# Re-timing the row sends, the routed weight loads and the last tile's products in a fused attention and mixture-of-experts block

## What was changed

The first group is ranked at tile 6 instead of 7, and sends begin in step 8 with three; no step has more than five. The routed weights come in four loads instead of two, of which the first two (experts 0 to 3 and 7 to 11) no longer wait for the last transposes of the softmax. ScalarE's splits wait for the load of their expert. In step 16 TensorE does the last tile's product with the values before it transposes tile 14's normalised rows. On VectorE the second shared sum comes behind the low part of the first pair's rows.

```diff
-LATE = 12
+LOADS = ((0, 4), (7, 12), (4, 7), (12, 16))
+LOAD_OF = {e: n for n, (first, end) in enumerate(LOADS) for e in range(first, end)}
...
-SENDS = {9: 4, 10: 4, 11: 4, 12: 4, 13: 5, 14: 5, 15: 6, 16: 3}
-RANKED_AT = (7, 10, 14)
+SENDS = {8: 3, 9: 4, 10: 4, 11: 5, 12: 4, 13: 4, 14: 4, 15: 4, 16: 4}
+RANKED_AT = (6, 10, 14)
...
             done(sp, "xlo", TILES - 1)
-            done(sp, "pT", B * UNITS - 1)
             sp.wait_ge(s_gb, 1)
-            load_routed(sp, 0, LATE, s_ld_w[0])
-            done(sp, "pv", TILES - 1)
-            load_routed(sp, LATE, E, s_ld_w[1])
+            for n, (first, end) in enumerate(LOADS):
+                if n == 2:
+                    done(sp, "pT", B * UNITS - 1)
+                if n == 3:
+                    done(sp, "pv", TILES - 1)
+                load_routed(sp, first, end, s_ld_w[n])
...
             def split_routed(e):
-                if e == 0:
-                    act.wait_ge(s_ld_w[0], 5 * 16)
-                if e == LATE:
-                    act.wait_ge(s_ld_w[1], 5 * 16)
+                act.wait_ge(s_ld_w[LOAD_OF[e]], 5 * 16)
                 done(act, "pv", TILES - 1)
...
                 for e in splits.get(n, []):
                     split_routed(e)
-            shared_out(UNITS_FIRST // SH - 1)
...
             x_lo_rows(0)
+            shared_out(UNITS_FIRST // SH - 1)
             for n in range(NPAIR + 1):
...
                 if s == LAST:
                     gate_up(1)
-                    transpose_back(s - 2)
                 t = s - 1
...
-                if 0 <= s - 2 and s < LAST:
+                if 0 <= s - 2:
                     transpose_back(s - 2)
```

More of the change, by code:

```diff
@@ L368, in adaln_block @@
         s_ld_wmod = [sem(f"ld_wmod{n}") for n in range(3)]
-        s_ld_s, s_ld_w = sem("ld_w_shared"), [sem(f"ld_w{n}") for n in range(2)]
+        s_ld_s, s_ld_w = sem("ld_w_shared"), [sem(f"ld_w{n}") for n in range(len(LOADS))]
         s_x = [sem(f"x_loaded{n}") for n in range(4)]
```

## The computation

```python
h = layernorm(x) * (1 + ca) + sa
x = x + ga * attention(h)               # layernorm, q/k/v of 256, causal softmax, o_proj, residual
h = layernorm(x) * (1 + cb) + sb
probs = softmax(h @ w_router)           # 16 experts
top_w, top_i = top_k(probs, 4)          # 4 per token, weights normalised to 1
g = silu(h @ we1[e]) * (h @ we3[e])     # routed experts, width 128
moe = sum over the 4 of top_w * (g @ we2[e])
shared = silu(h @ ws1) * (h @ ws3) @ ws2   # width 512
x = x + gb * (shared / 5 + moe * 4 / 5)
```

## Where the time went without the edit

| what | value |
|---|---|
| device time, median of 3 runs (lowest, highest) | 391.5 us (388.39, 392.74) |
| the profiled execution: its time, its span | 389.93 us, 388.1 us |
| busy, share of the span | PE 85%, DVE 70%, POOL 60%, ACT 52% |
| mean granted clock of TensorE | 0.942 of full speed |
| chain that ended last, by engine | PE 45%, POOL 24%, DVE 13%, issue 9%, DMA 4%, ACT 4% |
| largest lines of that chain | POOL xg_rows L637 15%; PE ps L1549, L1551, L1550 11% each |
| PE busy from 152.4 to 163.0 us (about step 15) | 9.16 of 10.60 us |

### Its profile

How to read it: one execution, slowest core, us unless ns; L and a number is a source line. 1 busy time by engine, 2 the same in 40 slices (tenths; PEclk the granted TensorE clock), 3 DMA queues, 4 the chain that set the end, 5 groups by cost and what they waited for, 6 DMA issues and landing times.

```text
span 388.1 us, 8218 instructions
## 1 busy us (share of the span) xinstructions
PE 330.2 (85%) x2360; PEld 308.3 (79%) x2360; DVE 271.8 (70%) x735; ACT 200.4 (52%) x436; POOL 231.8 (60%) x289
## 2 busy tenths in 40 slices
PE   3987999989688888699874299999999999999680
PEld 1777999889688888598674189999999999888570
DVE  1789988898887678726889646565656556348987
ACT  2456765665645644618636046666666666532210
POOL 1485776434888888857778106666666666732230
PEclk9989999999988999989988589999999999999996
DMA  6245600000111122599332345667666665249922
GB/s 225 101 143 185 179 27 16 14 15 17 61 62 61 63 77 78 184 335 351 115 117 97 85 109 162 190 185 202 182 191 191 189 189 166 104 145 414 403 94 81
DMA packets 54395, 56.36 MB, mean 145 GB/s; under 512 B 17265, under 2 KB 46705, under 8 KB 54353
## 3 DMA queue, kind: packets, MB, share of 16 engines
q1 hardware_dynamic: 46400, 34.21, 30.0%
q0 software_dynamic: 6864, 19.80, 13.7%
q10 hardware_dynamic: 1088, 1.84, 1.4%
HBM read 31.43 MB, written 24.40 MB: 144 GB/s over the span
## 4 chain that ended last, share of the span: by engine, by line
PE 45%; POOL 24%; DVE 13%; issue 9%; DMA 4%; ACT 4%; SPq 0%; POOLq 0%; DVEq 0%; ACTq 0%
POOL xg_rows L637 15%; PE ps L1549 11%; PE ps L1551 11%; PE ps L1550 11%; PE ps L1873 5%; POOL hrow L622 3%; DVE y_in L1314 2%; PE ps L1903 2%; POOL y_rows L666 2%; POOL rstd L596 2%; PE ps L1556 1%; DMA y_in<-y_rows 1%; DVE y_in L1320 1%; DMA cols<-in_L_c_dram 1%; DVE y_in L1327 1%
## 5 line engine op out<-in xcount | busy, mean ns | idle before, releaser
L666 POOL DMA_INDIRECT y_rows<-y_sb,aside x79 | 76.2, 965 | 52.3 <-ACT y_sb L933 39.2
L637 POOL DMA_INDIRECT xg_rows<-hrow,slot_u x64 | 69.1, 1080 | 18.4 <-issue 17.8
L1549 PE MATMUL ps<-rpool 128*128 128x256 f32 (+3 forms) x228 | 70.7, 310 | 3.4 <-DVE rpool L1062 2.3
L1551 PE MATMUL ps<-rpool 128*128 128x256 f32 (+3 forms) x228 | 67.4, 296 | 0.0
L1550 PE MATMUL ps<-rpool 128*128 128x256 f32 (+3 forms) x228 | 67.4, 296 | 0.0
L1549 PEld LDWEIGHTS ps<-rpool 128*128 128x128 f32 x228 | 45.6, 200 | 5.1 <-DVE rpool L1062 3.2
L1549 PE MATMUL ps<-w_hi_routed,xT_hi 128*128 x158 | 45.8, 290 | 2.2 <-DVE xT_lo L1479 2.2
L1550 PEld LDWEIGHTS ps<-rpool 128*128 128x128 f32 x228 | 45.5, 200 | 0.5
L1551 PEld LDWEIGHTS ps<-rpool 128*128 128x128 f32 x228 | 45.2, 198 | 0.6
L1551 PE MATMUL ps<-w_hi_routed,xT_lo 128*128 x158 | 45.3, 287 | 0.0
L1550 PE MATMUL ps<-w_lo_routed,xT_hi 128*128 x158 | 45.2, 286 | 0.0
(11 more groups left out here) (219 smaller groups left out, 968.9 us busy)
## 6 DMA issues: line engine op xcount, KB each, us to landing
xs<-xg_rows SPq DMA_DIRECT2D x79, 128.0 KB
y_in<-y_rows SPq DMA_DIRECT2D x8, 1024.0 KB, 13.4
w_raw_routed<-in_L_ffn_we_dram SPq DMA_DIRECT2D x4, 768.0 KB, 9.3
xg_rows<-empty SPq DMA_DIRECT2D x1, 2304.0 KB, 8.1
x_in<-in_L_attn_x_dram SPq DMA_DIRECT2D x16, 128.0 KB, 2.2
out_dram<-x SPq DMA_DIRECT2D x16, 128.0 KB, 1.9
wmod_sb<-in_L_wmod_dram ACTq DMA_DIRECT2D x3, 512.0 KB, 7.5
w_raw_routed<-in_L_ffn_we_dram SPq DMA_DIRECT2D x1, 1536.0 KB, 13.5
```

The lines of the kernel that those rows point to most:

```text
L637: nc.gpsimd.indirect_dma_start(out=xg, out_offset=bass.IndirectOffsetOnAxis(ap=slot_u[:, t, k:k + 1].bitcast(U32), axis=0), in_=hrow[:, t, ...
L666: nc.gpsimd.indirect_dma_start(out=yb, out_offset=bass.IndirectOffsetOnAxis(ap=dest[:, 2 * n + i:2 * n + i + 1].bitcast(U32), axis=0), in_ ...
L1549: nc.tensor.matmul(dst, w[0], x_[0], start=first, stop=False)
L1551: return nc.tensor.matmul(dst, w[1], x_[0], start=False, stop=last)
```

## On the chip

Slower: a run takes 1.3% more time than it did.

The change made the kernel slower. In ten runs each, the median went from 390.11 us (388.39 to 392.74) to 395.25 us (393.38 to 397.78), a ratio of 1.0131 with a 95% interval of 1.0098 to 1.0164. (The 391.5 us known at the time of the prediction are the median of the first three runs of the kernel before.)

What follows compares the result with a forecast made beforehand. From 94.7 us on GpSimd was taken to set the pace, its sends releasing the forty pairs. Gains of 3.8 + 3.4 = 7.2 us at most, less about 1.5 us, left about 6 us: 385.5 us, 8 in 10 between 380.5 and 390.5.

Steps and rivals of the forecast that it cites:

- the first three sends move into the idle 4.74 us of step 8: GpSimd, step 8: three sends fit into its idle wait for VectorE's statistics, 3 x 1.26 = 3.8 us.
- the end of its queue, at 219 us: VectorE before the pairs: it follows closely, having ended its queue 2.9 us before the first pair's subtraction.
- Three sends less on GpSimd's path, 3.8 us: GpSimd, steps 8 to 16: three sends go into step 8's idle time, 3.8 us; steps 9 to 16 carry 33, not 35.
- The break of 3.37 us before the last tile closes: GpSimd's wait for the last tile's statistics should close with the last products first and four sends in step 16; 3.4 us.
- TensorE leaves little room in step 15, 1.5 us off: TensorE, step 15: busy 9.16 of 10.6 us, little room for a shorter step; about 1.5 us taken off the gain.
- The way to slower, 396 us, by loads that stretch the sends: Steps 13 to 16: weight loads stretch sends from 0.96 to 1.43 us, VectorE's splits late; about 396 us; slower by over 1%: 0.07.
- The shared sum and the loads do little: Shared sum leaves VectorE's queue until after the first pair's subtraction; four loads mainly spare ScalarE waits that did not end last.

## Review

### Why the prediction was wrong

The forecast was 385.5 us, 6 us less than the 391.5 us known then; measured were 395.25 against 390.11 us, 5 us slower.

**The main cause.** Ranking the first group one step sooner put 2.2 us of counting on VectorE in front of the operation that makes the low part of the second sequence's value weights. TensorE waited 2.90 us for it instead of 0.66 us, its granted clock then fell from 1.00 to 0.50, and some 10 us of products ran at the lower level. Step 7, from one start of GpSimd's work to the next, grew from 10.17 to 17.53 us. With the early ranking alone in the kernel before, the kernel took 396.53 us (ratio 1.0202); with the early ranking and its sends taken out of the changed kernel, 388.32 us (0.9976). With the gap filled by 24 products that nobody uses, and the wait left as it was, the changed kernel took 390.44 us (0.9988); with the weight split moved ahead of the count, 389.28 us (0.9952). With the gap filled, step 7 took 13.01 us: 4.5 us of its growth were the clock.

The Trainium skill, in "TensorE: Matmul & The Clock Gate", Part 1: The HAM clock gate, says that the throttled clock is the default state and that activity releases it. The trace agrees with the two levels: 1.00 and 0.50 are the 2.4 and 1.2 GHz of the page. Of the release it shows no more than that the clock came back near 92 us, after TensorE had been busy without a break since 81.5 us.

**The step that failed: "the first three sends move into the idle 4.74 us of step 8".** The sends themselves fitted: step 8 took 8.56 us with them, and 8.37 us with the early ranking alone and no sends there. (Before it was 9.08 us, with the ranking's products still in it.) What failed is that this sum took the earlier destinations as free. It counted on GpSimd only, and had no term for the router's count, which has to come a step earlier on VectorE so that the sends can; what that cost was the 7.4 us of step 7. Of VectorE it looked at the end of its queue, at 219 us, not at what stood behind the moved operations at 78 us.

**Point by point.** *Three sends less on GpSimd's path, 3.8 us:* right as far as GpSimd goes; steps 9 to 15 carry 29 sends instead of 32 and took 64.30 instead of 68.00 us, 3.7 us less. That this meets the forecast is in part luck: with the early ranking alone and all 32 sends these steps already took 66.73 us, and 64.39 us with the new sends on top, so by these two profiles the sends account for 2.3 us of it. *The break of 3.37 us before the last tile closes:* only in part; 2.24 us remained. The last products no longer waited for GpSimd's rows, but TensorE came to the ranking of the third group, in front of them, some 2 us before VectorE had counted it (the last operation of the count ran from 158.69 to 158.95 us). From there to the last tile's products it had no other break than the 0.39 us shown. VectorE's and TensorE's timelines of the changed kernel:

```profile
158.69 0.26 DVE L1140 TENSOR_TENSOR before<-so_far,chosen 128x64 f32<-128x64 f32 x1
```

```profile
159.05 0.41 PE L1650 MATMUL ps<-chosen,earlier 128*128 128x64 f32 x2 [2.04 <-issue]
...
160.47 0.58 PE L1549 MATMUL ps<-rpool 128*128 128x256 f32 x1 [0.39 <-DVE rpool L1356]
160.85 0.42 PE L1550 MATMUL ps<-rpool 128*128 128x256 f32 x1
```

Products at half clock followed here too (0.50 from 161 to 163 us). This wait was 0.71 us before, 0.67 us with ranking and sends of before in the changed kernel, where the break did close, and 0.68 us with the early ranking but the old sends; with the early ranking and the new sends in the kernel before it was 2.05 us. With the gap of step 7 filled in the changed kernel it was 1.47 us, the clock stayed at 1.00 behind it, and 1.00 us of the break was left. So it comes with the even sends, and the gain from the new order, real with the sends of before, didn't add in full to theirs. That TensorE and VectorE set these steps once the sends gave way is argued from these waits; no run changed it by itself. *TensorE leaves little room in step 15, 1.5 us off:* the right engine; step 15 fell from 10.51 to 8.80 us with two sends less and GpSimd waited 0.56 us at its end, but the larger part was the 2.24 us left at the end of step 16.

*The way to slower, 396 us, by loads that stretch the sends:* its time was close, its mechanism wasn't it. The 64 sends took 68.0 us in all (1062 ns each) against 69.1 us (1080 ns) before, and the four loads stayed in the run of 388.32 us. *The shared sum and the loads do little:* borne out by the same run.

**What stays open.** With the last products first and no early ranking the sends ended 5 us sooner than before, measured from the start of step 7 (135.0 against 140.0 us), but the time is within 1% of before. In the profile of before the rest of the span behind the sends took 172.65 us. In the profiles of the six other kernels it took 174.5 to 175.3 us: 175.04 us in the changed one, and 174.9 us with the early ranking alone, where all the code of this stretch is that of before. So the 2.4 us by which this rest grew, of 5.5 us between the spans of the two profiles, is not shown to come from the changed parts. The one profile of before seems to stand apart there, and why stays open. The main cause does not hang on it. Among the six others, the three with the count ahead of the weight split and the gap left open took 142.6 to 143.8 us from the start of step 7 to the end of the sends, and 395.25 to 396.53 us in all; the three others took 135.0 to 138.8 us, and 388.32 to 390.44 us in all.

### What to carry to other kernels

Moving a small chain of operations to an earlier step is not free because its engine has idle time. VectorE did its operations in the order of the program here, so the count that began at 78.47 us held the weight split up until 80.65 us. Look up what stands right behind the new place, and which engine waits for that. The gap on TensorE cost its length and, behind it, the difference between the two clock levels for the products that followed, which was the larger part (4.5 of 7.4 us). Where GpSimd did not wait for TensorE's results, the lower clock cost nothing to be seen: with the ranking and sends of before in the changed kernel it was at 0.50 for 10 us in steps 9 and 10, and these took 9.75 and 9.63 us, against 9.76 and 9.74 us before. When a wait cannot be moved, products that nobody uses can be a cheap test, since they show what of a loss is the clock, or even a remedy: here 24 of them brought the changed kernel from 395.25 to 390.44 us.

### What the runs showed of the hardware

At the first product with the second sequence's value weights, TensorE's granted clock fell from 1.00 to 0.50 behind waits of 2.90, 2.91 and 2.92 us (the changed kernel, the early ranking alone, the early ranking with its sends). It stayed at 1.00 behind waits of 0.66 and 0.68 us (before, and the changed kernel with the ranking and sends of before).

The length of a wait alone did not decide it. At one product of step 9 the clock stayed at 1.00 behind a wait of 1.57 us before, and in the changed kernel with the ranking and sends of before it was 0.50 from 103 to 113 us behind a wait of 1.56 us. With the weight split moved ahead of the count, 0.50 followed a wait of 0.88 us.

In the changed kernel TensorE stayed at 0.50 to 0.52 from 81.5 to 92 us, much longer than the gap itself, although it was busy in all of these 10.5 us. Products of 128x256 followed each other after 0.21 us there and after 0.12 us at the upper level.
